# Shared feed-forward tiles moved into a written-out stage loop, and a weighted sum with the values as weights

**Profile.** One profiled execution on the slowest core, in us unless ns is written; L12 is line 12 of the kernel. 1 busy time (PEld: TensorE's weight loads), 2 busy tenths in 40 slices (PEclk: granted clock), 3 DMA queues, 4 the chain that ended last, 5 costly groups with the idle time before them and its releaser, 6 DMA issues.

```text
span 675.0 us, 15205 instructions
## 1 busy us (share of the span) xinstructions
PE 550.3 (82%) x4345; PEld 430.1 (64%) x4346; DVE 365.1 (54%) x1314; ACT 241.4 (36%) x702; POOL 276.4 (41%) x271
## 2 busy tenths in 40 slices
PE   2077778788878788878878799899999999999940
PEld 2066666666766667666668699677666666666630
DVE  5546888777788887788854532232233323332215
ACT  2444444434444443444324111133333333333310
POOL 1412224545534544544523500045555555555540
PEclk9989999988899998899889899999999999999985
DMA  8500422212222221222510123046656666656559
GB/s 264 184 12 14 130 69 86 85 44 89 92 69 82 92 62 64 92 84 80 178 54 34 63 100 104 0 63 103 101 97 98 102 103 99 97 96 106 95 85 336
DMA packets 63370, 64.29 MB, mean 95 GB/s; under 512 B 16112, under 2 KB 57456, under 8 KB 63216
## 3 DMA queue, kind: packets, MB, share of 16 engines
q1 hardware_dynamic: 48608, 43.60, 21.7%
q0 software_dynamic: 14448, 19.31, 17.5%
q10 hardware_dynamic: 288, 1.05, 0.4%
HBM read 35.71 MB, written 28.23 MB: 95 GB/s over the span
## 4 chain that ended last, share of the span: by engine, by line
PE 66%; DVE 12%; ACT 8%; issue 6%; DMA 4%; SPq 3%; DVEq 1%; POOL 0%; ACTq 0%; POOLq 0%
PE scores L1340 14%; PE scores L1349 13%; PE bank L1191 6%; PE scores L1116 5%; PE bank L1066 4%; PE bank L1080 3%; DVE mS L973 3%; PE scores L1126 3%; PE bank L1239 3%; PE scores L1356 3%; PE bank L1072 2%; PE scores L1095 2%; PE bank L1105 2%; ACT prob L533 2%; PE bank L1213 2%
## 5 line engine op out<-in xcount | busy, mean ns | idle before, releaser
L1340 PE MATMUL scores<-up_s,xn1T 128*128 x316 | 106.6, 460 | 0.7 <-ACT xn1T L642 0.7
L483 POOL DMA_INDIRECT acc<-cosT,sinT x40 | 62.4, 1560 | 100.5 <-DVE cosT L1034 92.6
L1349 PE MATMUL scores<-down_s,xn2T 88*128 x316 | 88.8, 403 | 1.6 <-DVE cosT L1034 1.5
L458 POOL DMA_INDIRECT routed<-xrow,sloti x64 | 63.1, 986 | 62.7 <-DVE sloti L814 48.1
L483 POOL DMA_INDIRECT acc<-cosT,probT x39 | 60.6, 1555 | 43.6 <-DVE cosT L1034 36.5
L442 POOL TENSOR_TENSOR kT<-kr,ks 128x256 f32<-128x256 f32 x16 | 11.6, 725 | 150.8 <-DVE ks L980 150.8
L1349 PEld LDWEIGHTS scores<-down_s,xn2T 88*128 88x128 f32 x316 | 53.5, 189 | 20.8 <-issue 14.8
L1340 PEld LDWEIGHTS scores<-up_s,xn1T 128*128 128x128 f32 x316 | 53.7, 190 | 17.6 <-issue 0.9
L650 ACT ACTIVATE xn2T<-scores 88x256 f32<-88x256 f32 x79 | 30.0, 380 | 72.4 <-PE scores L1356 72.4
L1072 PE MATMUL bank<-ident,prob 128*128 128x128 f32 x256 | 40.6, 296 | 17.3 <-ACT prob L533 16.5
L1191 PE MATMUL bank<-xn2T,xwq_s 128*128 128x128 f32 x256 | 43.4, 340 | 13.6 <-ACT xn2T L577 13.6
(11 more groups left out here) (190 smaller groups left out, 1068.0 us busy)
## 6 DMA issues: line engine op xcount, KB each, us to landing
up_s<-in_upw SPq DMA_DIRECT2D x16, 352.0 KB
sinT<-routed SPq DMA_DIRECT2D x40, 136.5 KB, 2.5
probT<-routed SPq DMA_DIRECT2D x39, 136.5 KB, 2.5
acc<-zeros SPq DMA_DIRECT2D x34, 128.0 KB, 1.9
down_s<-in_downw SPq DMA_DIRECT2D x16, 176.0 KB
routed<-pad SPq DMA_DIRECT2D x17, 136.5 KB, 2.3
ctxV<-in_ctxT SPq DMA_DIRECT2D x32, 64.0 KB, 2.1
xn3T_all<-acc SPq DMA_DIRECT2D x4, 512.0 KB, 6.3
```

The costliest lines, as they stand in the source:

```text
L458: pool.indirect_dma_start(routed, bass.IndirectOffsetOnAxis(ap=sloti[:, k:k + 1], axis=0), xrow[:], None).then_inc(S["scattered"], 16)
L483: pool.indirect_dma_start(acc[k % 2], bass.IndirectOffsetOnAxis(ap=xg[k][:, D:D + 1].bitcast(I32), axis=0), y[k], None, compute_op=ALU.add ...
L1340: last = pe.matmul(SB[0][:, 0:2 * INTER], xgT[:, h * P:h * P + P], up_s[:, bass.ds(e, 1), h, :].rearrange("p a n -> p (a n)"), start=h == ...
L1349: last = pe.matmul(SB[1][:, 0:D], aT[:, h, :], down_s[:, bass.ds(e, 1), h, :].rearrange("p a n -> p (a n)"), start=h == 0, stop=h == 1)
```

**Starting point.**

| what | before |
|---|---|
| median of the runs | 677.41 us |
| the profiled execution: its time / its span | 677.03 / 675.0 us |
| granted TensorE clock, mean of the span (share of full speed) | 0.955 |
| PE / DVE / ACT busy over the span | 550.3 / 365.1 / 241.4 us |
| a stage of the loop, 219.10 to 238.50 us: PE / DVE / ACT busy in 19.40 us | 15.66 / 15.86 / 8.73 us |
| the same line (query product, L1191) on the chain in two stages in a row | starts at 201.42 and 220.57 us |
| shared feed-forward (L1116), first and last matmul | 354.4 and 428.8 us |
| end of the routed part, begin of the last sums | about 660 us |

**Computes.**

```python
# cross-attention, 32 heads of width 8
w = softmax(logits, axis=-1)
attn = jnp.einsum('bhqk,bkhd->bqhd', w, v)
x = x + attn.reshape(b, n, 256) @ Wout + bout
# feed-forward on xt = layernorm(x)
for e in range(16):
    out = out + cw[:, e:e + 1] * (swiglu(xt @ expert_up_w[e].T) @ expert_down_w[e].T)
out = out + swiglu(xt @ shared_up_w.T) @ shared_down_w.T      # shared part, inner width 352
x = x + out
```

**Modification.** The stage loop is written out for all stages. The shared feed-forward of tiles 0 to 10 runs in stages 4 to 14: its up product behind the transposes of the probabilities, in banks of the scores, its silu with two loads of ACT's function table for each tile, its product before the scores, its down product behind the scores in bank 5. Tiles 11 to 13 run in stages 17 and 18, tiles 14 and 15 behind them. The weighted sum takes the values (32 columns, zero outside a head pair's own) as weights and the transposed probabilities as the moving side; a second set of products with ones gives the denominators in the same layout. The output comes out transposed; the division is a Ln and an Exp on ACT and three operations on DVE over 128x256.

```diff
-FILL = 5
+INLOOP = 11
...
+        def early(n):
+            return n - 4 if 4 <= n < 4 + INLOOP else None
...
         def loop1(eng, body):
-            for n in range(AHEAD + 1):
-                body(n, lambda k, n=n: k <= n)
-            with eng.Fori(AHEAD + 1, T - 1) as n:
-                body(n, lambda k: True)
-            for n in range(T - 1, T + AHEAD):
-                body(n, lambda k, n=n: n - k < T)
+            for n in range(T + AHEAD):
+                body(n, lambda k, n=n: 0 <= n - k < T)
...
# ACT, behind the copy of xn2T
+                if early(n) is not None:
+                    act.preload_act_table_set("silu_and_others")
+                    shared_silu(early(n))
+                    act.preload_act_table_set("natural_log_exp_and_others")
...
# ACT, behind the copy of oT1
                 if live(2):
-                    act.wait_ge(S["o2Tp_done"], c + 1)
-                    act.activation(o2T[:], B5[:, 0:D], ACT.Copy).then_inc(S["o2T_ev"], 1)
+                    act.wait_ge(S["av_done"], c + 1)
...
+                    act.activation(lden[:], B4[:, D:2 * D], ACT.Ln).then_inc(S["lden_done"], 1)
+                    act.wait_ge(S["lden_done"], c + 1)
+                    act.activation(rden[:], lden[:], ACT.Exp, scale=-1.0).then_inc(S["rden_done"], 1)
...
# DVE, behind the rotation of the queries
+                if early(n) is not None:
+                    shared_product(early(n))
                 if live(2):
                     dve.wait_ge(S["av_done"], c + 1)
-                    av = B4[:, 0:HEADS * 9].rearrange("p (h d) -> p h d", d=9)
-                    dve.reciprocal(rden[:, :, None], av[:, :, 8:9]).then_inc(S["rden_done"], 1)
                     dve.wait_ge(S["rden_done"], c + 1)
-                    dve.tensor_tensor(o2[:].rearrange("p (h d) -> p h d", d=HD), av[:, :, 0:HD],
-                                      rden[:, :, None].to_broadcast([P, HEADS, HD]), op=ALU.mult).then_inc(S["o2_done"], 1)
...
+                    dve.tensor_tensor(lden[:], B4[:, D:2 * D], rden[:], op=ALU.mult).then_inc(S["newton_step"], 1)
...
+                    dve.scalar_tensor_tensor(lden[:], lden[:], -2.0, rden[:], ALU.add, ALU.mult).then_inc(S["newton_step"], 1)
...
+                    dve.scalar_tensor_tensor(o2T[:], B4[:, 0:D], -1.0, lden[:], ALU.mult, ALU.mult).then_inc(S["o2T_ev"], 1)
...
# DVE, between the statistics of x1 and the maxima of the scores
+                if early(n) is not None:
+                    shared_sum(early(n))
...
# PE
-            def av(c0, c1):
-                for cc in range(c0, c1):
-                    for s_ in range(2):
-                        r = slice(SEQ * s_, SEQ * s_ + SEQ)
-                        last = pe.matmul(B4[r, 18 * cc:18 * cc + 18], probT[:, cc, r],
-                                         vblk[:, s_, cc, :, :].rearrange("p h d -> p (h d)"), start=True, stop=True)
+            def av(f):
+                for s_ in range(2):
+                    q = slice(SEQ * s_, SEQ * s_ + SEQ)
+                    for o, weights in ((0, lambda cc: vblk[:, s_, cc, :]), (D, lambda cc: onesblk[:, cc % 2, :])):
+                        o += P * f + SEQ * s_
+                        for half in range(2):
+                            for j in range(4):
+                                cc = 8 * f + 2 * j + half
+                                last = pe.matmul(B4[32 * j:32 * j + 32, o:o + SEQ], weights(cc), probT[:, cc, q],
+                                                 start=half == 0, stop=half == 1)
...
# PE, behind the four transposes of the probabilities
+                if early(n) is not None:
...
+                    shared_up(early(n))
...
-                    av(0, 8)
+                    av(0)
...
-                    av(8, 12)
+                    av(1).then_inc(S["av_done"], 1)
                 if live(0):
                     pe.wait_ge(S["p1T_ev"], a + 1)
                     pe.matmul(B5[:, 0:P], v1[:], p1T[:], start=True, stop=True).then_inc(S["oT1_done"], 1)
-                if live(2):
-                    av(12, 16).then_inc(S["av_done"], 1)
...
+                    if early(n) is not None:
+                        pe.wait_ge(S["saT_done"], early(n) + 1)
                     scores_of().then_inc(S["s_done"], 1)
-                if live(2):
-                    pe.wait_ge(S["o2_done"], c + 1)
...
-                    transpose2(B5, o2).then_inc(S["o2Tp_done"], 1)
+                if early(n) is not None:
...
+                    shared_down(early(n))
...
# PE, behind the stages
-            with pe.Fori(FILL + 1, T) as t:
-                shared_up(t)
-                shared_down(t - 1)
             shared_down(T - 1)
```

More of the change, by code:

```diff
@@ L84, in decoder_kernel @@
         identb = sb("identb", [P, P], BF16)
-        onesf = sb("onesf", [P, P])
+        onesf = sb("onesf", [P, E])
         freq = sb("freq", [P, 2])
@@ L145, in decoder_kernel @@
         hmask4 = sb("hmask4", [P, 4])
-        vblk = sb("vblk", [P, 2, 16, 2, 9])
+        vblk = sb("vblk", [P, 2, 16, 32])
+        onesblk = sb("onesblk", [P, 2, 32])
         mS = sb("mS", [P, 4, 8])
@@ L149, in decoder_kernel @@
         mT = sb("mT", [P, P], BF16)
-        rden = sb("rden", [P, HEADS])
-        o2 = sb("o2", [P, D])
+        lden = sb("lden", [P, D])
+        rden = sb("rden", [P, D])
         o2T = sb("o2T", [P, D])
@@ L318, in _ @@
             sp.dma_start(ctxK[:], ctxT[:, 0:P]).then_inc(S["ctxK_in"], 16)
-            for dst, src in ((inj, inject_rows), (tri, before), (ones, ones_b), (identb, identity_b), (onesf, ones_f),
+            for dst, src in ((inj, inject_rows), (tri, before), (ones, ones_b), (identb, identity_b), (onesf, ones_f[:, 0:E]),
                              (base_e, region_base), (iota, iota_e), (tokid, token_ids), (tileid, tile_ids), (pad, pad_rows)):
@@ L339, in step @@
                             .then_inc(S["ctxV_in"], 16)
-                if isinstance(n, int) and n == AHEAD:
+                if n == 1:
                     sp.dma_start(sup_s[:], supw).then_inc(S["sw_in"], 16)
@@ L408, in _ @@
             pool.memset(vblk[:], 0.0).then_inc(S["vblk_set"], 1)
-            pool.wait_ge(S["vblk_set"], 1)
+            pool.memset(onesblk[:], 0.0).then_inc(S["vblk_set"], 1)
+            pool.wait_ge(S["vblk_set"], 2)
             for hp in range(2):
-                pool.memset(vblk[64 * hp:64 * hp + 64, :, :, hp, 8:9], 1.0).then_inc(S["vblk_set"], 1)
-            pool.wait_ge(S["vblk_set"], 3)
+                for half in range(2):
+                    o = 16 * half + 8 * hp
+                    pool.memset(onesblk[64 * hp:64 * hp + 64, half, o:o + 8], 1.0).then_inc(S["vblk_set"], 1)
+            pool.wait_ge(S["vblk_set"], 6)
             wosum_half(pool, 0, "wosumP_step")
@@ L594, in step @@
                     act.preload_act_table_set("silu_and_others")
-                    shared_silu(0)
+                    shared_silu(INLOOP)
                 if live(2):
-                    act.wait_ge(S["o2Tp_done"], c + 1)
-                    act.activation(o2T[:], B5[:, 0:D], ACT.Copy).then_inc(S["o2T_ev"], 1)
+                    act.wait_ge(S["av_done"], c + 1)
+                    if not first(c):
+                        act.wait_ge(S["o2T_ev"], c)
+                    act.activation(lden[:], B4[:, D:2 * D], ACT.Ln).then_inc(S["lden_done"], 1)
+                    act.wait_ge(S["lden_done"], c + 1)
+                    act.activation(rden[:], lden[:], ACT.Exp, scale=-1.0).then_inc(S["rden_done"], 1)
                 if drain(n, 2):
-                    shared_silu(1)
+                    shared_silu(INLOOP + 1)
                     act.preload_act_table_set("natural_log_exp_and_others")
@@ L623, in step @@
                     probabilities(b, 0)
[L624 to L627, removed]
                 if drain(n, 3):
                     act.preload_act_table_set("silu_and_others")
-                    shared_silu(3)
+                    shared_silu(INLOOP + 2)
             loop1(act, step)
-            shared_silu(FILL - 1)
-            with act.Fori(FILL, T) as t:
-                shared_silu(t)
+            shared_silu(T - 2)
+            shared_silu(T - 1)
             def transposed(k, n):
@@ L878, in step @@
                     dve.tensor_tensor(qT[:], qr[:], qs[:], op=ALU.add).then_inc(S["qT_done"], 1)
+                if early(n) is not None:
+                    shared_product(early(n))
                 if live(2):
                     dve.wait_ge(S["av_done"], c + 1)
-                    av = B4[:, 0:HEADS * 9].rearrange("p (h d) -> p h d", d=9)
-                    dve.reciprocal(rden[:, :, None], av[:, :, 8:9]).then_inc(S["rden_done"], 1)
                     dve.wait_ge(S["rden_done"], c + 1)
-                    dve.tensor_tensor(o2[:].rearrange("p (h d) -> p h d", d=HD), av[:, :, 0:HD],
-                                      rden[:, :, None].to_broadcast([P, HEADS, HD]), op=ALU.mult).then_inc(S["o2_done"], 1)
+                    if not first(c):
```

(77 more changed lines are left out.)

20 lines of the change are left out of this document (9 added, 11 removed).

**Forecast.** PE was taken to bound the shared tiles behind the stages, PE and DVE to alternate on the chain inside a stage. Sum: 677 - 24 (saved behind and around the last stages) + 46 (added in stages) = 699 us, range 677 to 718.

**Effect.** Run time went up by 0.96%.

The kernel after takes 683.3 us (median of 11 runs, 682.08 to 687.56), the kernel before 677.83 us in the same runs; the ratio is 1.0096 (95% interval 1.0069 to 1.0123). It is slower by about 1% (5.5 us by the medians), and the forecast was 699 us. The profiled execution of after took 685.13 us, its span is 683.3 us.

The account below looks back on a forecast made before the run.

Parts of the forecast that it names:

- The tail: Behind the stages: padding writes and first gather run behind the tiles, routed part begins near 414 us, about 20 us saved.
- The cost of a stage: In each of 11 stages: 3.98 us of added PE work, partly hidden in waits; estimated 4 us each, 44 us.
- the queries' product later by 1.6 to 2.7 us: Inside a stage: the up product and the longer weighted sum delay the queries' product by 1.6 to 2.7 us.
- The doubled matmuls of the weighted sum: Weighted sum in a stage: 16 matmuls take 0.65 us now, so 64 more are up to 2 us.
- The delay of the maxima behind the scores: Behind the scores: division and shared sum, which waits for the down product, delay the maxima by about 2 us.
- The stages without a shared tile: Stages without a shared tile: 2 us added for them.
- The last stages: Around the last stages: one shared tile fewer, 4 us saved.
- The side: Whole kernel: slower; chance 0.72 of slower by over 1%, 0.13 within 1%, 0.15 faster by over 1%.
- The other side: Stages: overlapping 32-column matmuls make the new sum no dearer, shared work falls into waits; 1.5 us a stage, 670 us.

**Why the forecast had the side right and the size wrong.**

**What happened.** The change made the kernel slower by 1%, because what it adds to the stages is more than what it saves behind them. A stage with a shared tile takes 21.65 us where an undisturbed stage took 19.15, and eleven such stages together cost 18.6 us; the stages before them cost 3.1 us, the last stages 4.9 us and the routed part 1.4 us, whose cause stays open. Moving ten tiles away from the end saved 19.7 us, not the 40 us that they took there: the padding writes and the first gather, 22 us that had run beside the tiles, now stand alone on the chain. That makes 8.3 us in the two profiles and 5.5 us by the medians.

**The tail: right.** The forecast took 20 us of gain from the issue of the padding writes and the first gather. Measured: 19.7 us. Two runs support that it is this wait: with half of the writes on a second queue the kernel got 5.4 us faster than the kernel after, and with only six tiles in the stages and five put back into the wait it got 9.9 us faster, each uncertain by about 3 us.

**The cost of a stage: the step that failed.** The forecast put 4 us on each of eleven stages, 44 us: the queries' product later by 1.6 to 2.7 us, a range for which it shows no working, and the maxima later by about 2. It is 2.50 us for undisturbed stages and 1.69 us in the mean, 18.6 us. The path was the right one, its terms were too large and one was missing. The scores of a stage of before, between the queries' product at 201.42 us and the transpose of the maxima at 211.79:

```profile
205.71 1.12 PE L1095 MATMUL scores<-kblk,qT 32*64 32x256 f32 x32
```

From the transpose of the maxima to the next queries' product it was 8.78 us and is 9.99, so 1.2 more; from there to the scores 4.29 and 4.70, so 0.4 more; from there to the transpose of the maxima 6.08 and 6.96, so 0.9 more. Three things made the estimate too high:

- The doubled matmuls of the weighted sum were priced by the old time of one, up to 2 us more. They cost none: 64 of 128x64 on the old form took 36 ns each from start to start (0.57 us for 16), 128 of the new form take about 16 ns each, so the sum went from 2.3 to 2.1 us. The Trainium skill, page TensorEngine Tiling (Array Packing), section Tiling Modes, Key Properties, says that different tiles of the array can load weights and multiply in parallel; the trace agrees as far as it goes, since matmuls with 64 moving columns start every 16 ns where those with 18 started every 36, and neighbouring ones hold 32 columns of weights each and write four different groups of 32 partitions.
- The delay of the maxima behind the scores was put at about 2 us and is 0.9. The forecast named the division and the shared sum, which waits for the down product, as its causes together; they are in part prices of the same time. With the division left out, a stage with a tile still took 21.65 us, since the shared sum then waited 1.30 us for the down product; with the down product moved behind the output product as well it took 21.17 us. In a stage without a tile the division does count: the third stage took 20.21 us with it and 18.92 without. What holds a stage with a tile at 21.17 us stays open.
- The stages of before were taken to be 19.15 us long, from one of them. Five of eleven took 20.7 to 20.8 us, as the granted clock fell to half (1.2 GHz) behind waits of PE, and the queries' product ran at it. In the kernel after the clock was 1.00 in all eleven stages. That gave back 1.6 us for each of the five, about 8 us, and was not in the sum at all. That it is PE's idle time, and not something in the change, the kernel before shows with five useless transposes in two of its waits: stages of 19.17 us at full clock, and the whole kernel at 0.987 of its time. Why the clock fell in five stages and not in the six others, which have the same waits, is not shown.

The decomposition of the 2.50 us by runs: with the loop of the kernel before written out and nothing else, -0.19; the new sum with its division, +0.91 (no shared tile in the stages); the tile, +1.78. The stages without a shared tile were put at 2 us together. Up to stage 4 the profiles differ by 3.1 us, but this part holds the up product of the first tile already (the fourth stage is 1.25 us longer for it, 21.12 against 19.87 us with no tiles in the stages), the granted clock of the first two stages was 0.75 and 0.91 against 0.89 and 1.00, and it is the part that differs most from run to run.

**The last stages: wrong sign.** The forecast took 4 us off for one tile fewer; they cost 4.9 us more. Of this 2.8 us arise up to the count of the last tokens' experts (macc) and 2.1 us between it and the first padding write. Their rows in the chains of waits, before and after, and the end of the second part:

```profile
380.40 0.07 DVE macc L961
```

```profile
404.93 0.07 DVE macc L975
...
416.74 0.55 DVE saT L829
417.29 0.34 DVE tabT L1030
```

In the first part, stage 17 had a new wait: ACT loaded a function set between Ln and Exp (1.28 us), DVE had the shared product behind the division, and PE waited 2.75 us for it; from there to 411 us the granted clock was 0.68 in the mean. With the set that has both functions loaded once and the product ahead of the division, the last stages got 6.6 us shorter in the profile (the first part 6.3 of them) and the kernel 0.8% faster. The Trainium skill, page ScalarE: Activation LUTs, section Table sets: the hidden batching unit, says that one set holds Ln and Exp, so that both need one load; the trace agrees, in the stages, where that set was loaded by name, there is none between the two. The second part took 13.68 us instead of 11.58: the copy of the table of experts (tabT) stands on DVE right behind the product of the last shared tile (saT), and no run moved it away from there.

**The side: right, with luck.** The forecast had the kernel slower for 44 us in the stages. These cost 18.6 us, less than the 19.7 us saved behind them, so that the last stages, where the forecast saw a gain, helped to decide the side. With stage 17 put in the other order and nothing else the kernel was level with the kernel before (ratio 1.0018, 0.998 to 1.0057). That the time still lies within the forecast's range owes as much to this: 25 us too much for the stages and 9 us too little for the last ones offset each other in part.

**The other side.** The way in which the time could have ended faster, cheap matmuls and 1.5 us for a stage, was half right: the matmuls were cheap, and the mean of a stage came to 1.69 us, but through the clock of the kernel before and not through shared work that falls into waits, which left 2.50 us. The last stages then lost 9 us against its sum.

**What to carry to other kernels.**

When work is moved off the end of a phase, look at what else ran in that time: its gain ends where the next chain, here DMA issue, comes out from behind it, so move only as much as that and leave the rest: with five of the tiles left in the wait the kernel was 9.9 us faster than with all of them moved. Price a stage by the mean of all its instances and by the granted clock in each, not by one clean one, and do not add two delays that wait beside each other. Where short waits of PE are followed by a fall of its clock, useless matmuls in the waits can be worth more than moving real work into them: here 670.6 against 683.3 us.

**What the runs showed of the hardware that was not expected.**

- Five useless transposes in each of two waits of a stage, which shrank from 0.87 and 1.02 to 0.17 and 0.48 us, made the otherwise unchanged kernel 1.3% faster (670.6 us).
- Writing out the loop shortened an undisturbed stage by 0.19 us, and still the kernel took 690.15 us in its one run, as the granted clock fell to half in seven of its eleven stages, in the longest ones for about 12 us. Why the clock stayed down longer there than in the hardware loop was not found.
- Matmuls with 32 columns of weights and 64 moving columns started every 16 ns, 64 of them in 1.03 us.
- With the padding writes split over two queues, SP issued its eight in 8.25 us, about the pace of the sixteen on one queue (17.31 us), but the last of them took 4.17 us to land instead of 1.96.
